# Probability-value products issued in pairs in a decoder block's causal attention

## The edit

The products of two steps are issued together, after every fourth B job (after job 5, 9, 13, 17 and 21). The last two products of a group, where before it was the last one, run in the next group after its job 1, and in the last group behind all jobs. The ring of exponentials grows from four buffers to eight; the four new ones lie in the space of the transposed input x_T, which is not read between the projections and the end of attention.

```diff
@@ step_order
         if n == 1 and with_last:
-            out += [("Vp", NV - 1), ("Op", 1)]
+            out += [("Vp", NV - 2), ("Vp", NV - 1), ("Op", 1)]
         if n == A_SLOTS - 4 and with_last:
             out.append(("R", 0))
-        if n % 2 and n >= 3:
-            out.append(("V", (n - 3) // 2))
+        if n % 4 == 1 and n >= 5:
+            out += [("V", (n - 5) // 2), ("V", (n - 5) // 2 + 1)]
@@ build
-        pt = temps[:, 0:4096].rearrange("p (u h s) -> p u h s", u=4, h=2)
+        pt = [half[:, 0:4096].rearrange("p (u h s) -> p u h s", u=4, h=2)[:, u]
+              for half in (temps[:, :], xT[:].rearrange("p c t -> p (c t)")) for u in range(4)]
@@ ScalarE, group
-                        wait(act, pv_done, g * NV + ((n - 4) // 2 + 1))
-                        nc.scalar.activation(pt[:, n % 4, :, 0:w], ps[:, 2 + 2 * (n % 2):4 + 2 * (n % 2), 0:w],
+                        wait(act, pv_done, g * NV + ((n - 8) // 2 + 1))
+                        nc.scalar.activation(pt[n % 8][:, :, 0:w], ps[:, 2 + 2 * (n % 2):4 + 2 * (n % 2), 0:w],
                                              ACT.Exp, scale=SCALE).then_inc(b_exp, 1)
@@ TensorE, product
                     last = nc.tensor.matmul(ps[HS * h:HS * h + HS, 6, CH - w:CH], vg[:, u, j, h, :],
-                                            pt[:, (2 * p + h // 2) % 4, h % 2, 0:w],
+                                            pt[(2 * p + h // 2) % 8][:, h % 2, 0:w],
                                             start=(j == 0), stop=(P * (j + 1) == CH * (c + 1)))
@@ TensorE, after the groups
             groups(pe, group)
+            product(NV * (NG - 1), NG - 1, (NG - 1) % 3, NV - 2)
             product(NV * (NG - 1), NG - 1, (NG - 1) % 3, NV - 1)
```

## What the kernel has to compute

```python
Q = jnp.einsum('bsd,hkd->bhsk', x, WQ)
K = jnp.einsum('bsd,hkd->bhsk', x, WK)
V = jnp.einsum('bsd,hkd->bhsk', x, WV)
scores = jnp.einsum('bhqd,bhkd->bhqk', Q, K) / math.sqrt(d_k)
scores = jnp.where(causal, scores, -jnp.inf)
probs = jax.nn.softmax(scores, axis=-1)
attn = jnp.einsum('bhqk,bhkv->bhqv', probs, V)
return jnp.einsum('bhsv,hdv->bsd', attn, WO)
```

## The kernel as it stood

| | |
|---|---|
| median of 3 runs | 788.39 us (785.49 to 791.27) |
| profiled execution | 791.14 us, span 789.3 us |
| TensorE busy | 741.0 us (94%) |
| VectorE busy | 554.9 us (70%) |
| ScalarE busy | 380.1 us (48%) |
| products (L1014), TensorE | 768 matmuls, first at 83.4, last at 322.0 us |
| exponentials (L584), ScalarE | 192, 148.9 us busy |

### Profiler output for the unedited kernel

One profiled execution on the slowest core, in us unless ns is written; L12 is line 12 of the kernel. 1 busy time (PEld: TensorE's weight loads), 2 busy tenths in 40 slices (PEclk: granted clock), 3 DMA queues, 4 the chain that ended last, 5 costly groups with the idle time before them and its releaser, 6 DMA issues.

```text
span 789.3 us, 12650 instructions
## 1 busy us (share of the span) xinstructions
PE 741.0 (94%) x4632; PEld 496.5 (63%) x4632; DVE 554.9 (70%) x1195; ACT 380.1 (48%) x639; POOL 280.2 (35%) x285
## 2 busy tenths in 40 slices
PE   6688999999999998988999998999999999999994
PEld 3345443444444432554777787877888888888883
DVE  1287867768768670495778744699778768777777
ACT  2222666566566667323444434654444544544441
POOL 8323001240321315222113213574545545545542
PEclk9989999999999999999999978999999999999999
DMA  4865951523515000170000000000000000000000
GB/s 151 168 163 153 247 113 29 85 56 43 96 25 76 18 15 19 44 312 0 2 1 1 2 1 1 0 2 1 1 1 15 14 1 1 27 1 2 7 21 27
DMA packets 21316, 38.29 MB, mean 49 GB/s; under 512 B 5768, under 2 KB 9320, under 8 KB 20872
## 3 DMA queue, kind: packets, MB, share of 16 engines
q1 hardware_dynamic: 19688, 35.32, 19.0%
q0 software_dynamic: 1568, 2.18, 1.2%
HBM read 28.64 MB, written 8.65 MB: 47 GB/s over the span
## 4 chain that ended last, share of the span: by engine, by line
PE 72%; DVE 14%; issue 4%; ACT 3%; DMA 3%; POOL 2%; SPq 1%; POOLq 0%; DVEq 0%; ACTq 0%
PE ps L1118 19%; PE ps L1216 10%; PE ps L1014 9%; PE ps L990 8%; PE ps L972 7%; PE ps L1155 3%; PE ps L1136 3%; DVE neg_max L700 3%; DVE x_tok L875 3%; PE ps L1170 2%; PE ps L1145 2%; PE ps L977 2%; PE ps L993 2%; POOL stacks L429 1%; DMA stacks<-m_rows 1%
## 5 line engine op out<-in xcount | busy, mean ns | idle before, releaser
L700 DVE TENSOR_REDUCE neg_max<-ps 128x1 f32<-128x512 f32 (+3 forms) x304 | 180.6, 654 | 63.3 <-PE ps L977 50.2
L1118 PE MATMUL ps<-x_split,w_split 128*128 128x512 f32 x816 | 204.5, 400 | 0.7 <-POOL w_split L510 0.5
L584 ACT ACTIVATE temps<-ps 128x1024 f32<-128x1024 f32 (+1 forms) x192 | 148.9, 811 | 93.0 <-PE ps L993 68.3
L1118 PEld LDWEIGHTS ps<-x_split,w_split 128*128 128x128 f32 x816 | 152.0, 192 | 32.2 <-issue 1.4
L510 POOL TENSOR_TENSOR w_split<-stacks,w_split 128x512 fp32r<-128x512 f32 x70 | 90.5, 1292 | 129.5 <-ACT w_split L617 129.5
L972 PE MATMUL ps<-stacks 96*128 96x512 bf16 (+3 forms) x384 | 104.8, 331 | 13.3 <-DMA stacks<-qk_parts 7.3
L1216 PE MATMUL ps<-w_split,h_split 128*128 128x256 f32 x816 | 110.5, 285 | 6.5 <-DVE x_tok L875 5.2
L1216 PEld LDWEIGHTS ps<-w_split,h_split 128*128 128x128 f32 x816 | 106.4, 190 | 15.2 <-issue 10.6
L875 DVE SCALAR_TENSOR_TENSOR x_tok<-ps,o_norm,x_tok 128x256 f32<-128x256 f32 x256 | 105.5, 474 | 0.1
L990 PE MATMUL ps<-stacks 99*128 99x512 bf16 (+3 forms) x384 | 99.4, 328 | 2.9 <-DMA stacks<-m_rows 1.6
L623 ACT ACTIVATE temps<-ps 128x512 f32<-128x512 f32 x68 | 40.6, 597 | 112.7 <-PE ps L1118 112.6
(11 more groups left out here) (120 smaller groups left out, 888.6 us busy)
## 6 DMA issues: line engine op xcount, KB each, us to landing
stacks<-qk_parts SPq DMA_DIRECT2D x96, 128.0 KB, 5.5
qk_parts<-temps SPq DMA_DIRECT2D x8, 768.0 KB, 4.1
stacks<-in_w SPq DMA_DIRECT2D x1, 4352.0 KB, 13.9
stacks<-in_w SPq DMA_DIRECT2D x1, 2176.0 KB, 18.6
x_T<-in_xT SPq DMA_DIRECT2D x4, 512.0 KB, 7.6
x_tok<-in_x SPq DMA_DIRECT2D x1, 2048.0 KB, 12.5
out_tokens<-x_tok SPq DMA_DIRECT2D x16, 128.0 KB, 1.7
temps<-row_sums POOLq DMA_DIRECT2D x28, 64.0 KB, 2.5
```

The source lines that it names most:

```text
L584: nc.scalar.activation(pt[:, n % 4, :, 0:w], ps[:, 2 + 2 * (n % 2):4 + 2 * (n % 2), 0:w], ACT.Exp, scale=SCALE).then_inc(b_exp, 1)
L700: nc.vector.tensor_reduce(nmx[:, c, h0:h0 + nh, i], ps[:, A_BANKS[n % 3], 0:w * nh].rearrange("p (h k) -> p h k", h=nh), axis=AX.X, op=ALU ...
L1118: last = nc.tensor.matmul(ps[:, 2 * part + e % 2, :], w13s[:, split_buf(e), wp, k, P * part:P * part + P], xs[:, bass.ds(c, 1), xp, k, :], ...
```

## On the chip

The kernel now needs 1.2% more time.

The changed kernel takes 799.65 us (median of 4 runs, 797.89 to 802.54) beside 789.83 us for the kernel before on the same chip: ratio 1.0125, 95% interval 1.0089 to 1.0161, so about 9.8 us slower. The profiled execution has a span of 796.9 us, against 789.3. TensorE is busy 734.2 us (92%) where it was busy 741.0 us (94%): it does its work a little more densely and waits more.

The account below looks back on a forecast made before the run. The prediction took TensorE to bound the attention stage. Round trips saved, less losses in the last group, at group ends and from VectorE's bursts, gave 11.5 - 2 - 4 - 1 = 4.5 us faster: 784 us, range 777 to 790.

Parts of the forecast that it names:

- the term for VectorE's maxima: In attention, VectorE's maxima were to come more in bursts with paired products, costing 1 us.
- TensorE as the bound: In attention with interleaved maxima, TensorE was said to be the bound, its instructions following one another with hardly a gap.
- The price of a round trip: TensorE's switch to 32-column products and back: 0.24 us each, 48 trips vanishing, 11.5 us saved at most.
- The change of group: At each group's end, score jobs 20 and 21 wait for exponentials: 0.5 us per group, 4 us lost.
- The last group: In the last group, without interleaved maxima, ScalarE waits around the products: an estimated 2 us lost.
- The strongest way to slower: In attention, each pair starves ScalarE, then TensorE waits: 24 us against 11.5 gained, 801 us; slower by over 1%: chance 0.08.

## Afterwards

### Why the prediction was wrong

**The main cause.** The forecast was 784 us, 4.5 us faster than before, and the kernel took 799.65 us, 9.8 us slower. The step that failed is the term for VectorE's maxima, put at 1 us. Pairing the products saved TensorE what was counted, but for almost 2 us at a time TensorE produced no scores for maxima, and VectorE, which computes them from three banks and is busy 23.7 of the 26.9 us between its first maximum of a group and the end of its row-maximum work, could not make up for the pause. TensorE then waited for free banks. With maxima cut from 653 to 405 ns under both orders, the kernels took 782.65 us (single) and 783.27 us (pairs): the loss of 9.8 us shrank to 0.6 us (1.1 us in the traces at the end of attention), which the uncertainty covers. In the trace, the part of a group with interleaved maxima was 0.66 us longer with pairs (149.22 to 153.15 us over six groups) and became 0.51 us shorter once maxima were short.

**What bounds the stage.** The prediction began with TensorE as the bound, because its instructions follow one another with hardly a gap. That was too simple. TensorE had hardly a gap because VectorE just kept up: the kernel before gained 8.8 us from shorter maxima alone (791.42 to 782.65 us), with not one matmul less. Two engines were near the bound, and the change was costed on one.

**The price of a round trip: right.** About 0.24 us was read from the distance of starts. A pair of 512-column products takes 1.85 us instead of 2.00, and its second approach of 0.09 us goes too; with short maxima six groups became 3.06 us faster in the part with four merged trips each, where 6 x (4 x 0.24 - 0.43) gives 3.2 (0.43 us is the product that now runs in this part). The Trainium skill, on the page "TensorEngine Tiling (Array Packing)", section "Key Properties", says that changing the tiling mode drains TensorE. The traces fit that, with those 0.24 us for a change to 32-column products and back; no run parts the drain from the rest of the switch. The count was one too high: the last two products of the last group stood side by side before the change too, so 47 trips vanish and not 48. At that price they are 11.3 us of work saved, which is not 11.3 us of time.

**VectorE's bursts: 1 us forecast, about 8 us measured.** This term of the sum failed, and it turns the sign. The prediction gave 1 us without a working and did not ask how many maxima TensorE can be ahead: three banks hold two or three maxima of 0.65 us, and a pair lasts 1.85 us. Where 6 x (4 x 0.24 - 0.43) = 3.2 us should have been won in groups 1 to 6, 3.93 us were lost; in group 0, where 4 x 0.24 us should have been won, 0.18 us were lost. In a middle group VectorE stood still for 1.57 us at a pair, and had no slack later to win it back.

**The change of group: 4 us forecast, 6.5 to 9 us measured.** From a group's score job 18, the first with no maxima beside it, to the next group's first score job, a chain runs beside TensorE: maxima finished, transposed, copied by ScalarE behind two exponentials, and sent by three DMAs, before that first job may start. In the changed kernel one such stretch takes 241.72 - 234.79 = 6.93 us and ends in a wait for the DMA, 0.33 us of idle TensorE ahead of the next group's first score matmul:

```profile
241.72 0.39 PE L991 MATMUL ps<-stacks 99*128 99x512 bf16 x1 [0.33 <-DMA stacks<-m_rows]
```

The change moved a product of 0.67 us out of this stretch and saved a trip of 0.24 us, so TensorE had 0.9 us less to do, yet six stretches grew from 40.52 to 42.47 us, 0.3 us each. The missing 1.2 us for each of 7 changes are 8.7 us; with the two other traces of the same orders (41.32 us with single products, 41.45 with pairs) they are about 6.5. The forecast had the waits for exponentials: 3.0 us in ten waits of TensorE between 110 and 300 us, 0.6 us for each of the five changes in that window, where 0.5 was forecast and none was there before. What it left out is the DMA chain, which had no slack: TensorE's waits for it went from 1.6 us in two to 2.9 us in six. With pairs only for the last four products of each group, the kernel took 794.61 us, 3.4 us slower than before. No run changed the exponentials or the DMA alone, so the split is read from the traces and not shown.

**The last group: 2 us forecast, about 3.4 us measured.** The mechanism was right: with no maxima to fill in, TensorE waits for ScalarE in the steps without products (0.27, 0.80 and 0.31 us around one pair) and ScalarE for TensorE at the pairs (1.25 us). From job 18 of group 6 to the end the pairs cost 2.92 us net, although they took 1.7 us of work out of it (0.9 at the change of group, 5 trips of 0.24, less 0.43 for the moved product): 4.6 us of waits, of which 1.2 belong to the change of group. So the sum should have read 11.3 - 8.3 - 8.7 - 3.4 = -9.1 us, and attention ended 9.14 us later. With single products in the last group alone, that part took 28.96 us, as before the change (28.97), and the kernel 796.09 us.

**The strongest way to slower.** The prediction named ScalarE starving in every group, 801 us, as its strongest rival. The time was close by luck, as the engine was the wrong one: in groups with maxima it was VectorE. ScalarE's idle 1.86 us at a pair cost nothing there, since pairs won time in these stretches as soon as only VectorE was faster.

**Not the cause.** Eight buffers of exponentials, four of them in the space of the transposed input, with the old order took 791.95 us, ratio 1.0012 (0.9999 to 1.0025).

### What to carry to other kernels

When work on one engine is bunched to save a fixed price per switch, compare the length of the bunch with what its partners have in their buffers, and ask for each partner how much of the stretch it is busy: one that was busy 88% of it, behind three banks, turned each pause into lost time here. An engine that looks like the only bound because it has no gaps may be fed just in time by another; a copy of the kernel before with less work for that other engine shows it in one run (here 8.8 us from shorter maxima). Work that sits beside a chain of other engines and DMAs can cost nothing there: taking 0.9 us of it away did not shorten the stretch (40.52 to 42.47 us), and the moved product is paid where it lands. And look at the granted clock of a stretch before comparing its length between two traces.

### What the runs showed of the hardware that I had not expected

A 32-column product between full-width matmuls costs 0.24 us more than its columns in these traces (0.09 us ahead of it, 0.15 us behind it; it fits products of 128, 384 and 512 columns), and two products back to back pay it once: 1.85 us for two of 512 columns. A maximum over half as many columns took 405 ns instead of 653, so the columns do not explain all of its length: by those two means some 157 ns (2 x 405 - 653) do not shrink. The granted clock can fall for one short piece of one trace, and the profile then names no wait: with the clock at 0.52 a pair of products took 3.51 us instead of 1.86, and at 0.54 a single product took 1.81 us instead of 1.00. What started either fall is open.
